# First cross-attention stage: rows turned one step later and ahead of the weighing, residual added on GpSimd, exponential last on ScalarE

## The diff under test

In the first stage: the attention rows are turned, divided and normalized one step later (TA = TW + 1 = 5, T3 = 6), and TensorE does that turning ahead of the weighing instead of ahead of the turning of the exponentials. VectorE divides at the start of its step, GpSimd adds the residual, and VectorE takes the statistics where it did all of this before; the shift for the normalization moves behind the first lowering. On ScalarE the exponential goes from between the two copies of turned exponentials to the end of the step, and the normalization behind the copy of the attention rows. TensorE's rows wait for the division (`divided`) of the tile before, no longer for its sum with the residual. The inverse sums get a third buffer.

```diff
-    TA = TT2 + 1
+    TA = TT2 + 1 if enter else TW + 1
     T3 = TA + 1
+    IR = 2 if enter else 3
...
-    inverse = st.sb("inverse", [P, 2, H])
+    inverse = st.sb("inverse", [P, IR, H])
...
+        def add_residual(m):
+            pool.wait_ge(divided, m + 1)
+            pool.wait_ge(res_loaded[m % 2], (m // 2 + 1) * 16)
+            pool.tensor_tensor(y2[:, m % 2, :], y2[:, m % 2, :], res[:, m % 2, :], ALU.add).then_inc(y2_done, 1)
...
-            elif live(s + 2):
-                split_x(s + 2)
+            else:
+                if live(s - TA):
+                    add_residual(s - TA)
+                if live(s + 2):
+                    split_x(s + 2)
...
@@ scalar
-            if not enter and live(s - T3):
-                normalize_left(s - T3)
...
             if not enter and live(s - TW):
                 att_out(s - TW)
+            if not enter and live(s - T3):
+                normalize_left(s - T3)
             if live(s - TT2):
                 leave_turned(s - TT2, 0)
...
-            if live(s - TS):
+            if enter and live(s - TS):
                 exp(s - TS)
...
             if live(s - TT2):
                 leave_turned(s - TT2, 1)
+            if not enter and live(s - TS):
+                exp(s - TS)
...
@@ vector
-                dve.wait_ge(divided, m + 1)
-                dve.wait_ge(res_loaded[m % 2], (m // 2 + 1) * 16)
-                dve.tensor_tensor(y2[:, m % 2, :], y2[:, m % 2, :], res[:, m % 2, :], ALU.add).then_inc(y2_done, 1)
+
+        def measure_left(m):
             dve.wait_ge(y2_done, m + 1)
...
-            if not enter and live(s - T3):
-                shift_left(s - T3)
+            if not enter and live(s - TA):
+                leave_rows(s - TA)
...
-            if enter and live(s - T3):
+            if live(s - T3):
                 shift_left(s - T3)
...
             if not enter and live(s - TA):
-                leave_rows(s - TA)
+                measure_left(s - TA)
...
@@ tensor
             else:
                 pe.wait_ge(att_hi_done, m + 1)
-                wait(pe, y2_done, m)
+                wait(pe, divided, m)
...
+            if not enter and live(s - TA):
+                leave_rows(s - TA)
             if not enter and live(s - TW):
                 weigh(s - TW)
...
             if not enter and 0 <= s - NT - TS < 4:
                 up_first(s - NT - TS)
-            if not enter and live(s - TA):
-                leave_rows(s - TA)
```

More of the change, by code:

```diff
@@ L1609, in normalize @@
             pool.tensor_tensor(e[:, m % ER], e[:, m % ER],
-                               inverse[:, m % 2, :].unsqueeze(2).to_broadcast([P, H, SK]),
+                               inverse[:, m % IR, :].unsqueeze(2).to_broadcast([P, H, SK]),
                                ALU.mult).then_inc(probs_done, 1)
+        def add_residual(m):
+            pool.wait_ge(divided, m + 1)
+            pool.wait_ge(res_loaded[m % 2], (m // 2 + 1) * 16)
+            pool.tensor_tensor(y2[:, m % 2, :], y2[:, m % 2, :], res[:, m % 2, :], ALU.add).then_inc(y2_done, 1)
         def scale_left(m):
@@ L1916, in invert @@
             dve.wait_ge(sum_done, m + 1)
-            dve.reciprocal(inverse[:, m % 2, :], total[:, m % 2, :]).then_inc(inverse_done, 1)
+            dve.reciprocal(inverse[:, m % IR, :], total[:, m % 2, :]).then_inc(inverse_done, 1)
         def split_att(m):
@@ L1934, in leave_rows @@
                                   row_p[:, :].rearrange("p (h d) -> p h d", h=H),
-                                  inverse[:, m % 2, :].unsqueeze(2).to_broadcast([P, H, DH]),
+                                  inverse[:, m % IR, :].unsqueeze(2).to_broadcast([P, H, DH]),
                                   ALU.mult).then_inc(divided, 1)
-                dve.wait_ge(divided, m + 1)
-                dve.wait_ge(res_loaded[m % 2], (m // 2 + 1) * 16)
-                dve.tensor_tensor(y2[:, m % 2, :], y2[:, m % 2, :], res[:, m % 2, :], ALU.add).then_inc(y2_done, 1)
+        def measure_left(m):
             dve.wait_ge(y2_done, m + 1)
```

## The computation

```python
Q = q @ Wq.T + bq;  K = k @ Wk.T + bk;  V = k @ Wv.T + bv      # q = x, k = context of 77 keys, 16 heads of 32
scores = einsum('bhqd,bhkd->bhqk', Q_, K_) / D_HEAD ** 0.5
scores = where(tril(ones(Sq, Sk)), scores, -1e9)
sim = softmax(scores, axis=-1)
att_h = einsum('bhqk,bhkd->bhqd', sim, V_).transpose(0, 2, 1, 3).reshape(b, s, 512)
att_h = att_h + q
att_h = layer_norm(att_h, ln_g, ln_b)
ff = gelu(att_h @ W1.T + b1) @ W2.T + b2                       # 512 -> 2048 -> 512
x = ff + att_h
```

## Baseline

| | |
|---|---|
| time, median of 3 runs (lowest to highest) | 3660.32 us (3660.18 to 3663.08) |
| the profiled execution's own time | 3660.94 us |
| its span | 3659.2 us |
| granted clock of TensorE, mean | 0.988 |
| TensorE busy over the span | 3542.0 us (97%) |
| VectorE, ScalarE, GpSimd busy over the span | 1911.1, 1444.4, 1197.2 us |
| stretch 100 to 150 us (first attention): TensorE, VectorE, ScalarE, GpSimd busy | 48.07, 47.17, 38.47, 26.02 us of 50 |
| stretch 300 to 325 us: TensorE, VectorE, ScalarE, GpSimd busy | 18.90, 16.95, 18.22, 14.95 us of 25 |
| stretch 325 to 350 us: TensorE, VectorE, ScalarE, GpSimd busy | 20.20, 9.09, 12.61, 17.00 us of 25 |

### Profiler output for the unedited kernel

How to read it: one execution, slowest core, us unless ns; L and a number is a source line. 1 busy time by engine, 2 the same in 40 slices (tenths; PEclk the granted TensorE clock), 3 DMA queues, 4 the chain that set the end, 5 groups by cost and what they waited for, 6 DMA issues and landing times.

```text
span 3659.2 us, 56391 instructions
## 1 busy us (share of the span) xinstructions
PE 3542.0 (97%) x21224; PEld 2615.1 (71%) x21224; DVE 1911.1 (52%) x3933; ACT 1444.4 (39%) x2688; POOL 1197.2 (33%) x921
## 2 busy tenths in 40 slices
PE   8998999999999999999999999998999899999999
PEld 7987888888878864544544544547888778888887
DVE  6996333333332257666666766646777633333332
ACT  5786111111222225555555555554555541111111
POOL 3566200000221124545545445465555360000000
PEclk9999999999999979999999999999999999999999
DMA  3444111111235462313312312221223141100010
GB/s 118 137 125 133 58 47 50 49 51 49 83 127 201 177 173 65 91 45 79 88 46 78 91 46 76 67 70 50 82 70 90 59 132 35 35 34 34 34 39 19
DMA packets 227364, 286.68 MB, mean 78 GB/s; under 512 B 26390, under 2 KB 110102, under 8 KB 227120
## 3 DMA queue, kind: packets, MB, share of 16 engines
q1 hardware_dynamic: 224768, 280.50, 25.4%
q10 hardware_dynamic: 2352, 2.88, 0.3%
HBM read 173.49 MB, written 109.31 MB: 77 GB/s over the span
## 4 chain that ended last, share of the span: by engine, by line
PE 48%; issue 7%; POOL 6%; DVE 3%; ACT 1%; POOLq 0%; DVEq 0%; ACTq 0%
PE b_banks L1139 8%; PE b_banks L1157 8%; PE b_banks L1127 7%; PE b_banks L80 7%; PE b_banks L81 7%; PE b_banks L82 7%; PE b_banks L1166 4%; POOL b_e L1609 2%; DVE b_sa_part_max L1033 1%; POOL b_x_lo L1582 1%; POOL b_y L1605 1%; POOL b_res L1591 1%; PE b_banks L1173 1%; POOL b_rstd L1619 0%; ACT b_sa_pt L1080 0%
## 5 line engine op out<-in xcount | busy, mean ns | idle before, releaser
L1080 ACT ACTIVATE b_sa_pt<-b_banks 128x512 f32<-128x512 f32 (+3 forms) x1280 | 607.7, 537 | 477.5 <-PE b_banks L1139 470.2
L1033 DVE TENSOR_REDUCE b_sa_part_max<-b_banks 128x1 f32<-128x512 f32 x768 | 482.1, 682 | 156.0 <-PE b_banks L1127 155.3
L1139 PE MATMUL b_banks<-early_sa_q,early_sa_k 97*128 97x512 f32 (+3 forms) x1280 | 490.6, 402 | 6.0 <-ACT b_sa_pt L1080 5.6
L1127 PE MATMUL b_banks<-early_sa_k,early_sa_q 96*128 96x512 f32 (+3 forms) x1280 | 475.9, 391 | 12.4 <-DVE b_sa_ones L1019 4.7
L1139 PEld LDWEIGHTS b_banks<-early_sa_q,early_sa_k 97*128 97x128 f32 x1280 | 238.7, 190 | 294.5 <-ACT b_sa_pt L1080 151.9
L1036 DVE CUSTOM_DVE_ANT_0 b_sa_scrap<-b_banks,b_sa_mask_row 128x128 bf16<-128x128 f32 (+3 forms) x512 | 234.9, 486 | 173.7 <-PE b_banks L1127 169.9
L1127 PEld LDWEIGHTS b_banks<-early_sa_k,early_sa_q 96*128 96x128 f32 x1280 | 247.4, 194 | 104.3 <-DVE b_sa_part_max L1033 48.8
L336 ACT ACTIVATE b_ff_act_out<-b_banks,cols 128x512 f32<-128x512 f32 x128 | 88.4, 690 | 577.3 <-PE b_banks L82 577.3
L342 DVE CAST b_ff_h_hi<-b_ff_act_out 128x512 fp32r<-128x512 f32 x128 | 73.4, 573 | 458.9 <-ACT b_ff_act_out L336 458.9
L990 POOL TENSOR_TENSOR b_sa_acc<-b_sa_acc,b_sa_pt 128x1024 f32<-128x1024 f32 x128 | 304.2, 2399 | 19.6 <-ACT b_sa_pt L1080 19.0
L336 ACT ACTIVATE a_ff_act_out<-a_banks,cols 128x512 f32<-128x512 f32 x128 | 88.3, 690 | 558.6 <-PE a_banks L82 558.5
(11 more groups left out here) (241 smaller groups left out, 7750.7 us busy)
## 6 DMA issues: line engine op xcount, KB each, us to landing
early_sa_k<-qk SPq DMA_DIRECT2D x96, 256.0 KB, 4.2
early_sa_q<-qk SPq DMA_DIRECT2D x93, 256.0 KB, 4.6
a_ff_raw<-norm_t SPq DMA_DIRECT2D x64, 256.0 KB, 5.2
qk<-a_ff_w_hi SPq DMA_DIRECT2D x12, 1024.0 KB, 4.2
qk<-a_ff_w_lo SPq DMA_DIRECT2D x12, 1024.0 KB, 6.5
a_x_raw<-in_x_t SPq DMA_DIRECT2D x32, 256.0 KB, 3.8
a_res<-in_x SPq DMA_DIRECT2D x32, 256.0 KB, 3.6
y_a<-a_normed SPq DMA_DIRECT2D x32, 256.0 KB, 2.1
```

The lines of the kernel that those rows point to most:

```text
L1033: dve.tensor_reduce(found, mp[:, i % MP, 0:width], AX_X, ALU.max).then_inc(item_read, 1)
L1080: act.activation(pt[:, g % PT, h, start:CH], sc[:, (g * HG + h) % SC, start:CH], ACT.Exp, scale=SCALE).then_inc(exp_done, 1)
L1127: pe.matmul(mp[:, i % MP, 0:width], qs[n % QR][0:STACK, h, t * P:t * P + P], ks[u][block_][0:STACK, h, 0:width], start=True, stop=True).th ...
L1139: pe.matmul(sc[:, (g * HG + h) % SC, start:CH], ks[u][k // TT][0:STACK + 1, h, k % TT * P:k % TT * P + P], qs[n % QR][0:STACK + 1, h, star ...
```

## Timing with the edit

New time over old: 0.9984, so close to no change.

The changed kernel takes 3657.34 us (median of 12 runs, 3654.61 to 3660.62) against 3663.41 us for the kernel before on the same chip (median of 12). The ratio is 0.9984 with a 95% interval of 0.9977 to 0.9992: about 6 us less, within 0.2%. The profiled execution took 3656.5 us.

A forecast was written before the change was run, and what follows sets the result against it. The first attention's steps were taken as bound twice, by TensorE's wait for ScalarE's second copy and by VectorE's load. 3660.3 - 9 (steps) + 4 (end) = 3655.3 us; predicted 3655 us, 8 in 10 between 3648 and 3661.

The forecast's parts named there:

- The wait and its size: First attention, steady steps: TensorE's 0.32 us wait for ScalarE's second copy goes, leaving a step of about 8.4 us.
- VectorE's division ahead of its subtraction of the row maximum: First attention steps: division ahead of the first lowering, which the second scores wait for; 0.05 us taken back.
- VectorE as a second bound: First attention: VectorE, busy 47.17 of 50 us, has no room; GpSimd's taking of the residual frees 1.21 us.
- The steps: First attention: some 0.32 us saved a step over about 28 full steps, -9 us.
- The exponential's place: ScalarE, first attention: the 1.23 us exponential ahead of the second copy makes it late; moving it behind helps clear 0.32 us.
- The end: End of first attention: last rows normalized a step later, a GpSimd handoff, last PSUM copy uncovered; about +4 us.
- The handoff forecast: End of first attention: the last tile's chain gains a handoff to GpSimd, part of the about +4 us.
- The strongest way to the other side: First attention: division delays first lowering, TensorE stands 0.3 us a step, 9 us go: 3665 us; slower by over 0.2%: 0.12.

## Looking back

### Why the prediction was right, and where its steps were wrong

The prediction was 3655 us in a range of 3648 to 3661 us, most likely within 0.2%, as a gain of 9 us in the steps less 4 us at the end. Measured were 3657.34 us, a ratio of 0.9984 (0.9977 to 0.9992). The range and the size of the change were right. Both terms were too small, an earlier start of 1.75 us was not in the sum, and one of its two reasons was wrong. It is in part luck that the total came out near: in the traces start and steps gave 14.4 us instead of 9, and the end with the lowered clock behind it cost 7.6 us instead of 4. The forecast also started from 3660.3 us, the median of three runs, where the twelve runs of the kernel before gave 3663.41 us; the gain that it named was 5 us, the measured one 6.1 us.

**The cause of the gain** is that TensorE turns the attention rows of the tile before ahead of the weighing. With this in place TensorE no longer waits 0.32 us in each step for ScalarE's second copy of turned exponentials, and the plain step falls from 8.78 to 8.47 us. That needs the rows one step later together with their new place. With the rows one step later but in their old place, nothing else changed, the plain step stayed at 8.78 us and the kernel got slower (ratio 1.0011). With all of the change but the exponential's new place the step was 8.49 us. TensorE's new order was not changed by itself, so its share is read from the traces: in that kernel, as in the kernel before, ScalarE works from its first copy to the end of the second with no wait that the profile shows, for 3.91 and 3.77 us, and in the new order TensorE has the rows, about 0.5 us, to do meanwhile.

**The wait and its size: right.** The prediction took the weighing's wait of 0.32 us for ScalarE's second copy as what a step could gain, with the rows turned ahead of it to cover the copy. The plain step fell by 0.31 us, and the new order of TensorE, with the rows turned 0.53 us ahead of the weighing (155.37 and 155.90 us), is what did it. VectorE's division ahead of its subtraction of the row maximum, for which 0.05 us had been taken back, costs TensorE no wait in the steps: it was busy 50.00 us of 50.

**VectorE as a second bound: wrong.** The prediction said that VectorE, busy 47.17 of 50 us, had no room and that GpSimd's taking of the residual cleared it. With the residual put back on VectorE and all else as changed, the kernel took 3655.77 us, ratio 0.9984, the same as the changed one, with the same step of 8.47 us. With the residual left out of the kernel before, the step stayed at 8.77 us, and VectorE stood idle 1.15 us a step (19.6 us in 17) instead. The move to GpSimd gave nothing that can be measured. The addition was stretched by GpSimd, so VectorE's busy time was not all work. VectorE was close to a bound all the same: with the rows one step later as the only change, about half of the steps with a cast for the feed-forward stayed at 9.01 to 9.06 us, those in which the addition took 1.50 or 1.73 us and so delayed the scores. The new place of the addition is enough against that; it doesn't have to be on GpSimd.

**The steps: right in kind, too small.** The term was 28 steps of 0.32 us, 9 us; from the first to the last weighing the traces gave 12.6 us. Nearly all steps of 8.78 us gained the 0.3 us forecast. But the prediction took 8.78 us for all steps of before. Nine later ones were 9.04 to 9.32 us and gave 5.5 us in place of 2.9 us, and the first two gave 1.5 us. The nine were longer, since ScalarE has a cast for the feed-forward more there, its copy of the attention rows comes late, and TensorE's turning of the rows, then in the same step as their weighing, waits for it. With the residual left out of the kernel before they stayed as long (9.03 to 9.32 us), so VectorE's addition was not the reason. The kernel before, one such step:

```profile
198.26 0.63 ACT L297 CAST a_ff_x_hi<-a_ff_raw 128x512 fp32r<-128x512 f32 x1
...
201.37 0.61 ACT L1741 COPY a_att<-a_banks 128x512 f32<-128x512 f32 x1
...
202.03 0.65 PE L2122 MATMUL a_banks<-ident,a_att 128*128 128x128 f32 x4
```

The rows start 0.05 us after the copy ends, where in the plain step of the same kernel the copy was over 0.36 us ahead of them. In the changed kernel the rows are turned a step later, the copy has slack, and these steps are 8.47 us as well.

**The start: not in the prediction.** The first weighing came 1.75 us earlier. With the exponential last, the first projected queries don't stand behind an exponential that waits for VectorE, and TensorE's wait there falls from 1.72 to 0.38 us. The first weighing varies between kernels, with one execution profiled of each (45.1 to 46.7 us in three with the changed order, 48.5 to 50.8 us in four in which the exponential stands in the middle); 45.6 us with the exponential last alone fits the first group.

**The exponential's place: not needed for the step, and harmful alone.** The prediction named it as the reason that the copy was late and moved it as the first cure. The exponential moved alone made the kernel 10 us slower (3673.25 us, ratio 1.0029, plain step 9.14 us): from the start of the first copy to the end of the copy of the attention rows ScalarE took 6.86 us before and 7.46 us then. With the exponential no longer in between it waits 0.37 us for TensorE's projected queries, and the exponential's time comes behind. So the loop through the rows of the same tile took over, and TensorE waited 0.54 us a step for the copy of the attention rows. Moved back alone out of the changed kernel, the steps stayed at 8.49 us but the time rose to 3662.48 us, ratio 1.0000 (0.9990 to 1.0010). The start, 3.1 us later, explains a part of that. In the one execution that was profiled, the longest of its ten, a step at one half of the clock took another 2.6 us, and 5.0 us were lost behind the first attention, where nothing was changed; what the rest of the difference between the medians is stays open.

**The end: the right reasons, too small.** The term was +4 us, for rows normalized a step later, a handoff to GpSimd and a last copy that nothing covers. From the last weighing to the feed-forward proper it went from 17.50 to 23.40 us, +5.9 us, and the feed-forward's first matmuls then ran at a lowered clock, as this window of the changed kernel shows (granted clock 0.64):

```profile
332.00:336.00 4.00, 4.00 (x13) 3.16 (x12) 0.21 (x1) 0.00 (x0) 0.00 (x0) 0.64 0.74 219
```

In the kernel before the clock fell a little earlier, ahead of the feed-forward proper: it was granted at 0.58 between 336 and 340 us, so that loss lies within the 17.50 us. Behind the start the lower clock cost 1.7 us: from the start of the feed-forward to its first layer-norm turning it was 117.0 us before and 118.7 us after. The later step is the cause, not the handoff to GpSimd: with the residual back on VectorE the end was 23.33 us, and with the rows one step later as the only change 22.34 us, while the three kernels with the old lag had 17.5 to 18.6 us. The handoff forecast cost nothing to speak of. Part of the end is the chain through GpSimd: its reciprocal deviation computed ahead of the weight splits in the last steps shortened the end to 21.13 us, though no shorter time is shown for it (ratio 0.9978 against 0.9984, with intervals that overlap).

**The strongest way to the other side** (VectorE's division pushes the second scores by 0.3 us a step) did not come: in all four kernels with this order the plain step was 8.47 to 8.49 us.

The account is then: start -1.75, steps -12.60, end +5.90, clock behind it +1.7, together -6.7 us, against -6.1 us between the medians.

### What to carry to other kernels

An engine that shows next to no idle time in an in-order pipeline needn't be what sets the step, though it can be the next bound behind it: follow the loop of waits that closes over one step, here first turning, copy, exponential, projected queries, second copy, weighing, and see which links it has. Take that loop and the next longest one together: moving one link (the exponential) out of the first loop made the second longer (9.14 us a step) and cost 10 us, and a lag of one step more, which cuts the second, made room. A step of lag is paid for at the end, where nothing covers it, so look for what the last tiles' chain passes through and keep fillers behind it.

### What the hardware showed that was not expected

VectorE's addition of two operands in SBUF (128x512) took 0.69 us at the least, 1.23 us in the median of the kernel before and 1.50 to 1.74 us in most of the steps with feed-forward splits. The timeline of the kernel before shows why:

```profile
195.14 1.29 POOL L1627 TENSOR_TENSOR a_normed<-a_normed,a_rows 128x512 f32<-128x512 f32 x1
195.48 1.50 DVE L1939 TENSOR_TENSOR a_y<-a_y,a_res 128x512 f32<-128x512 f32 x1
...
196.39 1.75 POOL L306 TENSOR_TENSOR a_ff_x_lo<-a_ff_raw,a_ff_x_hi 128x512 fp32r<-128x512 f32 x1
```

The addition ends 0.55 us after GpSimd's instruction that had started ahead of it, and GpSimd's next one, which overlaps the addition's end, takes 1.75 us instead of the 1.30 us that it takes in the changed kernel. In the step at 159 us it is the same: GpSimd's ends at 160.25, the addition at 160.79. The Trainium skill, "SBUF — State Buffer", in the section "SBUF: two separate sides", says that the port pair that VectorE and GpSimd share is an exclusive lock and not a split of bandwidth, and that a VectorE instruction with two inputs in SBUF takes it against a GpSimd instruction that reads SBUF. By that rule the later one waits until the earlier one is done; the trace agrees to within 0.15 us (the addition ends 0.54 and 0.55 us behind GpSimd's instruction and takes 0.69 us alone). It cost the kernel before nothing, as with the addition left out its steps were as long. With the rows one step later as the only change it made about half of the steps with casts 0.2 to 0.3 us longer.

The clock of TensorE also fell to one half behind short waits, and not in every execution. In two steps near the end of the first attention TensorE waits 1.37 to 1.48 us and then 1.15 us. With the exponential back in the middle the clock fell in the first of them (10.97 us instead of 8.42 us, granted at 0.50 in one stretch of 4 us), with the reciprocal deviation ahead of the weight splits in the second (10.24 us instead of 7.86 us, also at 0.50). In the changed kernel and in the one with the residual back on VectorE, with the same waits, it was granted at 1.00 through both.
